# Running the last two layers of a batch in 18 slots inside the front of a later batch

## What was changed

The back part of batch k-3 is cut into 18 slots, which stand at fixed points between the operations of the front of batch k in turn k, on the engines concerned. It therefore runs one turn later than before. Its scratch tiles are the buffers of the picks, which the front doesn't use at that time, and its matmuls have PSUM banks 5 and 6 to themselves; the front's own use of these banks moves to banks 0, 1, 2, 3 and 4. Only the addition of the layer-2 output (`outs_vector`) stays at the end of a turn. The steps of summing that were done in the back part are done among the heads (`due(2)` in place of `due(1)`) and, for four steps, at the next turn's start (`HELD = 4`). Turns 16 to 18 have no front; there all 18 slots follow one another before the heads. One more turn is added at the end, and `h` has four buffers in place of three.

```diff
-HELD, BACK = 2, 2
+HELD = 4
-PLACES = (17, 5)
-MAIN = (STEPS - HELD - BACK) * GROUP
+PLACES = 21
+SLOT_COUNT = 18
+MAIN = (STEPS - HELD) * GROUP
...
+        b_y, b_t64 = (flat(b)[:, 0:2 * C].rearrange("p (t c) -> p t c", t=2) for b in (bv, v16))
+        b_yT, b_qT, b_kT = qp[0:C], flat(cs)[0:C, 0:T], flat(cr)[0:C, 0:T]
...
-        def ln_vector(dve, seen, h, dst, copies=1):
+        def ln_vector(dve, seen, h, dst, copies=1, slot=None):
...
             nc.vector.bn_aggr(mv[:, 1], stat[:, 1]).then_inc(s_ln_var, 1)
+            back_vector(dve, seen, slot)
             dve.wait_ge(s_ln_std, seen(s_ln_std))
...
-        def att_tensor(pe, seen, q, k, val, causal):
-            sims(pe, ps[6], q, k, causal).then_inc(s_att_sim, 1)
+        def att_tensor(pe, seen, q, k, val, causal, slots):
+            sims(pe, ps[1], q, k, causal).then_inc(s_att_sim, 1)
+            back_tensor(pe, seen, slots[0])
             pe.wait_ge(s_att_exp, seen(s_att_exp))
...
             last.then_inc(s_att_out, 1)
+            back_tensor(pe, seen, slots[1])
...
+            back_tensor(pe, seen, 5)
 
             sum_rows(pe, seen, seen.due(2))
...
             last.then_inc(s_e_gate, 1)
+            back_tensor(pe, seen, 11)
             for t in range(2):
                 for c in range(2):
                     nc.tensor.matmul(ps[1 + t][0:P, :], actT[:, c, tile(t)], V("l1_wd")[:, 512 * c:512 * c + 512],
...
+        def back_vector(dve, seen, slot):
+            if not seen.back or slot is None:
+                return
+            h = h4[seen.of % 4]
+            if slot == 0:
+                b_stats(dve, seen, h)
+            elif slot == 1 or slot == 14:
+                b_norm(dve, seen, h, b_y).then_inc(s_b_y, 1)
...
+            elif slot == 5:
+                dve.wait_ge(s_l3_kvs, seen(s_l3_kvs))
+                nc.vector.tensor_tensor(b_m64, ps[6][0:64, 0:72], K("mask3", 64), ALU.mult).then_inc(s_l3_m, 1)
...
+        def back_tensor(pe, seen, slot):
...
+            elif slot == 5:
+                pe.wait_ge(s_l3_m, seen(s_l3_m))
+                for t in range(2):
+                    last = nc.tensor.matmul(ps[5][0:P, 72 * t:72 * t + 72], b_qT[:, tile(t)], b_m64, start=True, stop=True)
+                last.then_inc(s_l3_num, 1)
...
-                sum_rows(pe, seen, seen.due(1))
+                sum_rows(pe, seen, seen.due(2))
...
-        TURNS = range(B + 2)
+        TURNS = range(B + 3)
...
                     if k < B:
                         front_tensor(pe, seen, k)
                     else:
                         placed_tensor(pe, seen)
+                        for slot in range(SLOT_COUNT):
+                            back_tensor(pe, seen, slot)
                         sum_rows(pe, seen, seen.due(13))
                     heads_tensor(pe, seen, k - 2)
                     if k < B:
                         turned_tensor(pe, seen, k)
-                    if k >= 2:
-                        back_tensor(pe, seen)
                     sum_rows(pe, seen, seen.rest())
```

More of the change, by code:

```diff
@@ L88, in __init__ @@
         self.work, self.units, self.place = [], 0, 0
-        self.heads, self.dense, self.items, self.points = False, False, 0, 0
+        self.heads, self.dense, self.back, self.of, self.items, self.points = False, False, False, 0, 0, 0
     def __call__(self, sem, n=1):
@@ L103, in turn @@
         carried = [(k - 2) * STEPS + u for u in range(STEPS - HELD, STEPS)] if 2 <= k <= B else []
-        main = [(k - 1) * STEPS + u for u in range(STEPS - HELD - BACK)] if 1 <= k < B else []
-        back = [(k - 1) * STEPS + u for u in range(STEPS - HELD - BACK, STEPS - HELD)] if 1 <= k < B else []
+        main = [(k - 1) * STEPS + u for u in range(STEPS - HELD)] if 1 <= k < B else []
         end = [(k - 1) * STEPS + u for u in range(STEPS)] if k == B else []
-        self.first, self.work, self.units, self.place = carried + main, carried + main + back + end, 0, 0
-        self.heads, self.dense, self.items, self.points = 2 <= k, 1 <= k <= B, 0, 0
+        self.work, self.units, self.place = carried + main + end, 0, 0
+        self.heads, self.dense, self.items, self.points = 2 <= k < B + 2, 1 <= k <= B, 0, 0
+        self.back, self.of = k >= 3, k - 3
     def due(self, places):
         self.place += places
[L113 to L118, removed]
+        done, self.units = self.units, min(-(-self.place * len(self.work) // PLACES), len(self.work))
         return self.work[done:self.units]
@@ L147, in tower @@
         pk_w = sb("pk_w", [128, 8 * NK])
-        h3 = [sb(f"h3_{i}", [P, 2, C]) for i in range(3)]
+        h4 = [sb(f"h4_{i}", [P, 2, C]) for i in range(4)]
         yT3 = [sb(f"yT3_{i}", [2 * C, T]) for i in range(3)]
@@ L335, in tower @@
         s_m_out = sem("m_out")
+        s_b_var = sem("b_var")
+        s_b_std = sem("b_std")
+        s_b_y = sem("b_y")
+        s_b_yT = sem("b_yT")
+        s_b_yTc = sem("b_yTc")
         s_l3_q = sem("l3_q")
@@ L382, in ln_vector, with ln_scalar @@
             dve.wait_ge(s_ln_y, seen(s_ln_y))
-        def ln_scalar(act, seen, dst=None, units=0, parts=C):
+        def ln_scalar(act, seen, dst=None, units=0, parts=C, slot=None):
             act.wait_ge(s_ln_var, seen(s_ln_var))
             nc.scalar.activation(std[:], mv[:, :, 1], ACT.Sqrt, bias=eps[:]).then_inc(s_ln_std, 1)
+            back_scalar(act, seen, slot)
             keep_sums(act, seen, seen.due(units))
@@ L538, in front_vector @@
                 dve.wait_ge(s_weights, 6 * 16)
-            ln_vector(dve, seen, h, y)
-            att_vector(dve, seen, h, False)
+            ln_vector(dve, seen, h, y, slot=0)
+            back_vector(dve, seen, 1)
+            att_vector(dve, seen, h, False, 3)
             ln_vector(dve, seen, h, y2, 2)
+            back_vector(dve, seen, 4)
             dve.wait_ge(s_l0_logit, seen(s_l0_logit))
@@ L884, in front_scalar @@
             keep_sums(act, seen, seen.due(3))
-            ln_scalar(act, seen, yT, units=1)
+            ln_scalar(act, seen, yT, units=1, slot=0)
             act.wait_ge(s_att_gT, seen(s_att_gT))
-            nc.scalar.activation(qT[:, 0], ps[5][0:64, 0:T], ACT.Copy).then_inc(s_att_qk, 1)
-            att_scalar(act, seen, False)
+            nc.scalar.activation(qT[:, 0], ps[0][0:64, 0:T], ACT.Copy).then_inc(s_att_qk, 1)
+            back_scalar(act, seen, 1)
+            att_scalar(act, seen, False, 3)
             ln_scalar(act, seen, yT2[:], units=1, parts=2 * C)
@@ L997, in front_tensor @@
                 own = slice(C * (c % 2), C * (c % 2) + C)
-                nc.tensor.matmul(ps[(0, 1, 2, 5)[n % 4]][0:P, :], yT2[own, tile(t)], latt[own, 512 * (c // 2):512 * (c // 2) + 512],
+                nc.tensor.matmul(ps[(0, 1, 2, 4)[n % 4]][0:P, :], yT2[own, tile(t)], latt[own, 512 * (c // 2):512 * (c // 2) + 512],
                                  start=True, stop=True).then_inc(s_l0_xw, 1)
             seen(s_l0_prod, 4)
+            back_tensor(pe, seen, 5)
             sum_rows(pe, seen, seen.due(2))
@@ L1055, in front_tensor @@
                 own = slice(C * (k % 2), C * (k % 2) + C)
-                last = nc.tensor.matmul(ps[(0, 1, 2, 5)[k]][0:P, :], yT3[b % 3][own, tile(k // 2)], pk_w[own], start=True,
+                last = nc.tensor.matmul(ps[k][0:P, :], yT3[b % 3][own, tile(k // 2)], pk_w[own], start=True,
                                         stop=True)
@@ L1192, in back_vector @@
-            nc.vector.memset(v_sb[:, :, C:C + H3], 1.0).then_inc(s_dve, seen.one())
-            nc.vector.tensor_scalar(u64[:, :, 0:C], kx[:, :, 0:C], 0.0, None, ALU.max).then_inc(s_dve, seen.one())
-            nc.vector.tensor_scalar(t64[:, :, 0:C], kx[:, :, 0:C], 0.0, None, ALU.min).then_inc(s_l3_pre, 1)
-            dve.wait_ge(s_dve, seen.steps)
-            dve.wait_ge(s_l3_exp, seen(s_l3_exp))
-            nc.vector.tensor_tensor(t64[:, :, 0:C], t64[:, :, 0:C], u64[:, :, 0:C], ALU.add)
@@ L1204, in back_vector, with b_stats, b_norm @@
-            dve.wait_ge(s_dve, seen.steps)
-            nc.vector.reciprocal(g64[:, :, 0:H3], g64[:, :, 0:H3]).then_inc(s_dve, seen.one())
+        def b_stats(dve, seen, h):
+            for t in range(2):
+                nc.vector.bn_stats(b_stat[:, t], h[:, t]).then_inc(s_dve, seen.one())
+            dve.wait_ge(s_dve, seen.steps)
+            nc.vector.bn_aggr(b_mv[:, 0], b_stat[:, 0])
+            nc.vector.bn_aggr(b_mv[:, 1], b_stat[:, 1]).then_inc(s_b_var, 1)
+        def b_norm(dve, seen, h, dst):
+            dve.wait_ge(s_b_std, seen(s_b_std))
+            nc.vector.reciprocal(b_rstd[:], b_std[:]).then_inc(s_dve, seen.one())
+            dve.wait_ge(s_dve, seen.steps)
+            for t in range(2):
+                last = nc.vector.tensor_scalar(dst[:, t], h[:, t], b_mv[:, t, 0:1], b_rstd[:, t:t + 1], ALU.subtract, ALU.mult)
+            return last
@@ L1206, in back_vector, with cap_vector @@
+        def cap_vector(dve, seen, t):
+            own = K("own")[:, t * T:(t + 1) * T]
```

(147 more changed lines are left out.)

262 lines of the change are left out of this document (135 added, 127 removed).

## What the kernel has to compute

```python
h = _L0_tok_ref(x, ...)
h = h + _L0_attn_ref(_layernorm(h), ...)
h = h + _L0_ffn_ref(_layernorm(h), ...)
h = h + _L1_attn_ref(_layernorm(h), ...)
h = h + _L1_ffn_ref(_layernorm(h), ...)
h = h + _L2_attn_ref(_layernorm(h), ...)
h = h + _L2_ffn_ref(_layernorm(h), ...)      # top 16 of 4096 keys for each of 8 heads, rows of a table, causal attention
h = h + _L3_attn_ref(_layernorm(h), ...)     # linear attention, W_m, layer norm, two matmuls, layer norm
h = h + _L3_ffn_ref(_layernorm(h), ...)      # a score for each token, the upper half goes through gelu(x w1 + b1) w2 + b2
```

## Baseline

| | |
|---|---|
| median of three runs | 4314.66 us (4312.89 to 4316.1) |
| profiled execution, own time | 4313.05 us |
| its span | 4311.2 us |
| mean granted TensorE clock | 0.714 |
| PE busy | 2969.2 us (69%) |
| DVE busy | 2650.5 us (61%) |
| ACT busy | 1436.7 us (33%) |
| POOL busy | 2794.4 us (65%) |

### Its profile

One profiled execution on the slowest core, in us unless ns is written; L12 is line 12 of the kernel. 1 busy time (PEld: TensorE's weight loads), 2 busy tenths in 40 slices (PEclk: granted clock), 3 DMA queues, 4 the chain that ended last, 5 costly groups with the idle time before them and its releaser, 6 DMA issues.

```text
span 4311.2 us, 54314 instructions
## 1 busy us (share of the span) xinstructions
PE 2969.2 (69%) x16742; PEld 1764.4 (41%) x16742; DVE 2650.5 (61%) x12757; ACT 1436.7 (33%) x3607; POOL 2794.4 (65%) x2916
## 2 busy tenths in 40 slices
PE   5366577776767777776776777677676767767824
PEld 3134344343434434353443434444353444434413
DVE  4758466575856657576565757656575765757412
ACT  2122233332424333242333424233332423334403
POOL 0276776757677676757767576776767667676670
PEclk8568576676857768586776868677686867768855
DMA  2022222222222222222222222222122222212210
GB/s 76 18 59 82 59 77 65 60 75 58 82 59 74 67 58 76 59 82 58 72 69 58 76 59 80 61 73 68 53 82 59 81 59 67 66 53 82 71 53 6
DMA packets 123562, 279.34 MB, mean 65 GB/s; under 512 B 53676, under 2 KB 55724, under 8 KB 122886
## 3 DMA queue, kind: packets, MB, share of 16 engines
q0 software_dynamic: 93184, 191.03, 16.0%
q1 hardware_dynamic: 30086, 84.84, 6.1%
HBM read 274.68 MB, written 0.99 MB: 64 GB/s over the span
## 4 chain that ended last, share of the span: by engine, by line
DVE 26%; PE 22%; ACT 7%; issue 3%; POOL 2%; DMA 0%; DVEq 0%; POOLq 0%
PE psum L1366 3%; DVE lw L574 2%; POOL rowbuf L1072 2%; DVE kvn L580 2%; DVE qT L1139 2%; DVE cr L810 1%; PE psum L1034 1%; DVE kT L1139 1%; PE psum L396 1%; PE psum L435 1%; DVE y L380 1%; PE psum L1356 1%; DVE prT L1173 1%; DVE stat L368 1%; DVE i L758 1%
## 5 line engine op out<-in xcount | busy, mean ns | idle before, releaser
L1072 POOL DMA_INDIRECT rowbuf<-table,idxT x2912 | 2794.2, 960 | 1419.0 <-issue 881.5
L1356 PE MATMUL psum<-ranks,half_sb 128*128 128x484 f16 x512 | 206.8, 404 | 249.3 <-DVE kT L1139 126.3
L1139 DVE SCALAR_TENSOR_TENSOR qT<-psum,actT 128x484 f32<-128x484 f32 x256 | 167.3, 653 | 195.8 <-ACT actT L945 195.6
L1099 PE MATMUL psum<-rowbuf,wmain 128*32 128x128 f32 x4608 | 226.7, 359 | 80.4 <-DMA rowbuf<-table,idxT 74.3
L1366 PE MATMUL psum<-qT,ring 128*128 128x242 f32 x1024 | 281.5, 401 | 0.0
L1366 PE MATMUL psum<-kT,ring 128*128 128x242 f32 x1024 | 274.3, 393 | 0.0
L998 PE MATMUL psum<-latt,yT 64*121 64x512 f32 x512 | 235.7, 910 | 50.3 <-DVE lw L574 50.3
L945 ACT ACTIVATE sm<-psum 128x484 f32<-128x484 f32 x256 | 147.8, 577 | 265.7 <-PE psum L1352 265.7
L1366 PEld LDWEIGHTS psum<-qT,ring 128*128 128x128 f32 x1024 | 222.4, 217 | 21.3 <-issue 3.4
L386 ACT ACTIVATE std<-mv,eps 121x2 f32<-121x2 f32 x176 | 52.0, 296 | 530.7 <-DVE mv L371 529.7
L1356 PEld LDWEIGHTS psum<-ranks,half_sb 128*128 128x128 f16 x512 | 50.7, 99 | 434.8 <-DVE qT L1139 244.8
(11 more groups left out here) (355 smaller groups left out, 6472.8 us busy)
## 6 DMA issues: line engine op xcount, KB each, us to landing
ring<-blocks SPq DMA_DIRECT2D x128, 512.0 KB
rowbuf<-table,idxT POOLq DMA_INDIRECT x2912
xwin<-x SPq DMA_DIRECT2D x32, 272.2 KB
xT_sb<-xT SPq DMA_DIRECT2D x32, 62.5 KB
const_sb<-const SPq DMA_DIRECT2D x1, 1227.0 KB
half_sb<-half SPq DMA_DIRECT2D x1, 1182.0 KB, 23.3
rowbuf<-lattice SPq DMA_DIRECT2D x1, 1024.0 KB, 21.1
out<-h SPq DMA_DIRECT2D x16, 60.5 KB
```

What stands on the lines that cost most here:

```text
L1072: pool.indirect_dma_start(rowbuf[:, n % SLOTS, i], None, table, bass.IndirectOffsetOnAxis(ap=idxT[b % 2][:, at:at + 1], axis=0))\
L1099: last = nc.tensor.matmul(ps[7][32 * g:32 * g + 32, 0:128], weights_of(b, u * GROUP + i), rowbuf[:, (b * UNITS + u) % SLOTS, i], start=a == 0,
L1139: nc.vector.scalar_tensor_tensor(masked[j % 2], ps[5][:, 0:DENSE * T], 64.0, expd[j % 2], ALU.is_gt, ALU.mult)\
L1356: nc.tensor.matmul(ps[5][:, 0:DENSE * T], half_of("sel", 128 * j), ranks[:], start=True, stop=True)\
```

## A guess before measuring

The back part's hand-over chain lengthens each turn, with GpSimd's gathers as a floor of some 230 us a turn. Gains of 221 us (turns 3 to 15) and 23 (turn 2), less 5 (end), make 239: 4075 us, between 4010 and 4150.

## Timing with the edit

New time over old: 0.9376, so faster.

The changed kernel takes 4045.69 us (median of four runs, 4035.78 to 4055.65) against 4315.38 us before. The ratio is 0.9376, with a 95% interval of 0.9351 to 0.9401. The profiled execution took 4035.78 us, with a span of 4034.0 us; it is the fastest of the four, 10 us under their median. The time lies in the range of the prediction, 29 us under the predicted 4075 us.

What follows compares the result with a forecast made beforehand.

Steps and rivals of the forecast that it cites:

- The back part is a chain of hand-overs: Turn's end: 32.8 us runs through the back part alone, with no engine as its limit.
- stretched by 12 us: Front: slots that don't fit engine gaps or wait for their producers give back 12 us a turn, by estimate.
- the sums moved among the heads cost 4 us: Heads, where both engines are busier: the summing steps moved there give back 4 us a turn.
- 16 us given back, 17 us net: Turns 3 to 15: 16 us, half of the 32.8, is given back, leaving a net 17 us a turn.
- the places that I named: Front: TensorE slots 2 and 15 before transposes, 11 before expert matmuls, 5 before a sum; 9 and 13 on VectorE.
- no turn can fall below some 230 us: GpSimd's gathers: idle only 22.8 us a turn waiting for indices, which sets a floor of some 230 us.
- Turn 2 gains at most 23 us: Turn 2 loses its back part and gets no slots; its gain is at most 23 us.
- The end has two back parts in series, saves nothing and costs 5 us: End of the kernel: two back parts in series save nothing; 5 us is added.
- The gain of the 13 turns: Turns 3 to 15: 17 us net for each of 13 turns, 221 us together.
- The way by which it might have been slower: In-order engines wait inside slots, stretching each of 13 fronts by over 35 us: about 4345 us; slower given 0.04.

## Looking back

### Why the prediction was right

The main cause: the back part, a chain of small operations handed from engine to engine, stood alone between two fronts and took 32.8 us of each turn; spread over the front in 18 slots it costs 8.1 us a turn (230.3 us with the slots and 222.2 without, both with fewer gathers). Run in the new kernel but in one piece, the same work makes the turn 257.6 us long, against 230.9 us spread out, and the whole kernel takes 4386.7 us, more than before. The 13 turns that have slots gained 284 us together; the start and turns 1 and 2 gained 31 us, the end lost 37 us, and the profiled executions differ by 277 us.

Point by point:

- *The back part is a chain of hand-overs, no engine is its limit, and 32.8 us of it leave the chain.* Right. After the change the first matmul of the next front starts 0.1 us behind the copy of the picked values, and the busy times of VectorE and TensorE over the span changed by under 40 us while the span fell by 277 us.
- *The front has room, but is stretched by 12 us, and the sums moved among the heads cost 4 us: 16 us given back, 17 us net.* The mechanism was right, and this is the term that was mis-sized: the turn fell by 21.8 us, so 11.0 us are given back. Of these, 8.1 us are the slots, by the two kernels with 160 gathers. Taking 22 gathers out with the slots in place shortened the turn by 0.6 us. The remaining 2.3 us (222.2 us without slots and with fewer gathers, against 252.7 less 32.8) stand where I put the 4 us of the moved sums, but no run moves the sums alone. The 12 us were an estimate from the stage's busy times, without terms that could be checked one by one, and they are too high for the mean only: in the usual late turn, with the lower clock in its front, the slots cost some 10 us. Of the places that I named, the experts (3.4 us) and the causal attention (3.0 us) showed in the marks; the attention of layer 0 hardly did (0.9 us with all five slots about it), nor did slot 5 ahead of a sum (0.6 us).
- *GpSimd is idle for only 22.8 us a turn, so no turn can fall below some 230 us.* Right over many turns, wrong for a single one. With 182 gathers and no slots five turns took 225.3 us, and the changed kernel itself has turns of 226.6 and 227.0 us: the gathers fall behind for a while, and only when TensorE waits for rows (14.7 us in one late turn) does the turn settle at about 229 us. The changed kernel, at 230.9 us, lies just above that: 182 gathers took it 229.1 to 231.0 us, and in a late turn of 232.1 us GpSimd waits 1.1 us. With 160 gathers and all slots the turn hardly moved (230.3 us), and with 160 gathers and no slots it fell to 222.2 us. So in the changed kernel the chain through VectorE, TensorE and ScalarE decides, though in the late turns by a microsecond or so only, and in the early short turns it runs ahead of the gathers.
- *Turn 2 gains at most 23 us.* It gained 19.4 us. What I had not counted is turn 1, which gained 9.3 us: in the kernel before, TensorE waited 15.3 us for gathered rows in it, and such a line is not among the waits of that turn afterwards. The sums are now spread over more places and come later. No run took this apart. The line of the kernel before:

```profile
PE psum L1099 <- DMA rowbuf<-table,idxT: 15.3, 3, 6.8
```

- *The end has two back parts in series, saves nothing and costs 5 us.* Seen, but priced far too low: the end costs 37.4 us. Batch 14's back part now runs alone between the heads of batch 14 and those of batch 15. With it left out, the kernel took 4010.7 us, 35.0 us less, and the end was 353.5 us long, nearly the 350.5 us of before. The order of the sums did help (the last gather was issued 252 us behind its indices before and 234 us after), but this was used up by the heads of batch 14, which now end 27 us behind the last gather's issue and stand in the chain.

So that the forecast came close is in part luck. The gain of the 13 turns was put 63 us too low and the cost of the end 32 us too low; the start and turn 1 gained 11 us that were not in the sum, and turn 2 fell 4 us short. That makes a gain of 277 us instead of 239. By the medians the gain is 270 us, since the profiled execution was the fastest, and the forecast came out 29 us too high. The way by which it might have been slower, engines waiting inside a slot for each other so that a front grows by over 35 us, did not occur; the largest step in the marks is 3.4 us. That this is because a slot mostly finds its input made a slot earlier is read from the code, not tested.

### What to carry to other kernels

Where a stage is a chain of short operations that hop between engines and none is busy for much over half of it (here at most 21.2 of 36.3 us), its cost isn't its work but its hand-overs, and cutting it into pieces that stand in another stage's waits removes most of it (here 32.8 us became 8.1 us). Each piece should need only what the piece before it has long made, and have tiles and PSUM banks of its own. Ask at once for two things: which engine has the next limit (here GpSimd, 22.8 us away: with no slots in the fronts at all, the turns became only 3.1 us shorter), and what the shift costs at the end, where no stage is left to hide in: one turn of delay put a whole back part of 35 us on the critical path, an eighth of the gain.

### What the runs showed of the hardware

- The length of a turn goes with TensorE's granted clock in its front. In the changed kernel the turn that begins at 644.8 us takes 226.6 us, and from turn 7 on all nine take 232.0 to 232.2 us; over their first 133 us, up to the picks, the granted clock is 0.66 in the short turn and 0.59 to 0.61 in the long ones. With 160 gathers it is alike: 226.4 us at 0.66, 228.2 at 0.65, 230.4 at 0.62 and 232.2 at 0.59. It need not reach the end of a turn: without slots, turns that begin with a stretch at 0.74 and at 1.00 both took 222.0 us. No run set the clock, so this is read from the rows. The timeline of TensorE shows the same expert matmuls (L1073, four of 512 columns in each line), first in the early turn, then in a late one:

```profile
735.84 3.21 PE L1073 MATMUL psum<-w_sb,actT 128*121 128x512 f32 x4
740.03 1.98 PE L1073 MATMUL psum<-w_sb,actT 128*121 128x512 f32 x4
```

```profile
2579.69 3.72 PE L1073 MATMUL psum<-w_sb,actT 128*121 128x512 f32 x4
2585.33 3.50 PE L1073 MATMUL psum<-w_sb,actT 128*121 128x512 f32 x4
```

  The second line of each takes 1.98 us and 3.50 us. The stages over these two lines, with the granted clock third from the end:

```profile
740.00:742.20 2.20, 2.20 (x6) 0.92 (x6) 1.93 (x6) 0.00 (x0) 1.59 (x3) 1.00 0.14 32
...
2585.30:2588.80 3.50, 3.50 (x6) 1.17 (x5) 3.09 (x12) 0.00 (x0) 2.59 (x4) 0.55 0.16 40
```

  One ran at the upper of the two levels (2.4 GHz), the other nearly wholly at the lower (1.2 GHz). TensorE's work before it was alike: in the 45 us up to 735 us it was busy for 29.3 us, in the 44 us up to 2579 us for 28.4 us. It may also bear on the spread of the changed kernel's runs, 4035.8 to 4055.7 us, but their mean clocks (0.721 to 0.732) don't follow their times, and one trace can't show it. The Trainium skill, "TensorE: Matmul & The Clock Gate", section "What's actually happening", says that the array's clock has these two levels. The rows agree: the second line of the early turn has a granted clock of 1.00, and the late one's, 0.55, is nearly the lower level. The Trainium skill says in the same section that the same kernel can meet the clock in another phase from run to run. The rows show such a difference between two turns of one run; between runs no trace here shows it.
- A gather is mostly issued every 1.25 us (0.95 us busy and 0.30 us idle), in the front as well as among the picks; a few take up to 2.2 us. At 1.25 us it makes 182 x 1.25 = 227.5 us a batch; 229 us were seen where the gathers were the limit, and 229.1 to 230.9 us for the batches of the changed kernel for whose indices GpSimd didn't wait. For some turns the kernel can run faster than its gathers (225.3 us), since the sums can come closer behind the fetches for a while, before the waits for rows set in.
- Spreading the slots also spared table loads: ScalarE has 3555 instructions instead of 3607, which is 4 fewer in each of 13 turns, and 72 us less busy time. With the slots in one piece there are 3607 again. The Trainium skill, "ScalarE: Activation LUTs", section "What ACT_TABLE_LOAD costs", gives about 1283 ns for a load. The traces agree with 1.28 us for each, and 52 loads less are 67 of the 72 us. What these loads were worth on the chain wasn't measured by itself.
